# Clipped eight-wide attention: scores clipped first, the maximum taken from these, the subtraction on GpSimd

### Which function is being tuned?

```python
def _L0_xattn_ref(query, key_value, Wq, bq, Wk, bk, Wv, bv, Wo, bo):
    NUM_HEADS = 16
    CLAMP = 10000.0
    ...
    scale = D ** (-0.5)
    q = (query @ Wq + bq).reshape(B, Nq, H, D).transpose(0, 2, 1, 3)
    k = (key_value @ Wk + bk).reshape(B, Nkv, H, D).transpose(0, 2, 1, 3)
    v = (key_value @ Wv + bv).reshape(B, Nkv, H, D).transpose(0, 2, 1, 3)
    attn = jnp.einsum('bhqd,bhkd->bhqk', q, k) * scale
    attn = jnp.clip(attn, -CLAMP, CLAMP)
    attn = jax.nn.softmax(attn, axis=-1)
    ...
    x = jnp.einsum('bhqk,bhkd->bqhd', attn, v).reshape(B, Nq, Cq)
    return x @ Wo + bo
```

### What does the change do?

VectorE now clips the scores between both bounds, from PSUM to SBUF, and takes the maximum from the clipped scores in SBUF; the clamp of the maximum is gone. GpSimd's cap becomes the subtraction of the maximum, in place. The wait by which the next scores may overwrite the PSUM banks is on the clip instead of the shift. ScalarE takes the first half's exponential ahead of the copy of the second half of the batch before, as the other two attention stages do already. In these two (`clip` false) nothing else differs.

```diff
-                def cap(b, h):
+                def subtract_maximum(b, h):
                     u = 2 * b + h
-                    pool.wait_ge(shifted, u + 1)
-                    nc.gpsimd.tensor_scalar(sc[:, u % 4, :, :], sc[:, u % 4, :, :], 0.0, None, ALU.min).then_inc(capped, 1)
+                    pool.wait_ge(max_step, u + 1)
+                    nm = negmax[:, u % 4, :].rearrange("p (q a) -> p q a", a=1).broadcast_to([T, HALF, nk])
+                    nc.gpsimd.tensor_tensor(sc[:, u % 4, :, :], sc[:, u % 4, :, :], nm, ALU.add).then_inc(shifted, 1)
...
                    if clip:
-                        cap(t, 0)
+                        subtract_maximum(t, 0)
                     if spread_on_pool and t + 1 < B:
                         spread_keys(t + 1)
                     if clip:
-                        cap(t, 1)
+                        subtract_maximum(t, 1)
...
                    if b >= 1:
-                        pe.wait_ge(shifted, 2 * b)
+                        pe.wait_ge(clipped if clip else shifted, 2 * b)
...
-                    if clip:
-                        act.wait_ge(capped, u + 1)
-                    else:
-                        act.wait_ge(shifted, u + 1)
+                    act.wait_ge(shifted, u + 1)
...
-                    if t < B and not clip:
+                    if t < B:
                         exponential(t, 0)
                     if mixed and t + 3 < B:
                         mix_one(t + 3)
                     if 0 <= t - 1 < B:
                         copy_pT(t - 1, 1)
-                    if t < B and clip:
-                        exponential(t, 0)
...
+                def clip_scores(b, h):
+                    u = 2 * b + h
+                    dve.wait_ge(scored, b + 1)
+                    nc.vector.tensor_scalar(sc[:, u % 4, :, :].rearrange("p (a j) n -> p a (j n)", a=2),
+                                            core.psum[:, S_BANK + 2 * h:S_BANK + 2 * h + 2, 0:QUAD * nk],
+                                            CLAMP / scale, -CLAMP / scale, ALU.min, ALU.max).then_inc(clipped, 1)
+
                 def maximum(b, h):
                     u = 2 * b + h
-                    dve.wait_ge(scored, b + 1)
-                    if causal and h == 1:
-                        dve.wait_ge(hidden, b + 1)
-                    nc.vector.tensor_reduce(negmax[:, u % 4, :].rearrange("p (a j) -> p a j", a=2), scores(h), X_AXIS, ALU.max,
-                                            negate=True).then_inc(max_step, 1)
-
-                def clip_maximum(b, h):
+                    if clip:
+                        dve.wait_ge(clipped, u + 1)
+                        nc.vector.tensor_reduce(negmax[:, u % 4, :], sc[:, u % 4, :, :], X_AXIS, ALU.max, negate=True).then_inc(max_step, 1)
+                    else:
+                        dve.wait_ge(scored, b + 1)
+                        if causal and h == 1:
+                            dve.wait_ge(hidden, b + 1)
+                        nc.vector.tensor_reduce(negmax[:, u % 4, :].rearrange("p (a j) -> p a j", a=2), scores(h), X_AXIS, ALU.max,
+                                                negate=True).then_inc(max_step, 1)
+
+                def shift(b, h):
                     u = 2 * b + h
                     dve.wait_ge(max_step, u + 1)
-                    nc.vector.tensor_scalar(floor_at[:, u % 4, :], negmax[:, u % 4, :], CLAMP / scale, -CLAMP / scale, ALU.min, ALU.max).then_inc(max_clipped, 1)
-
-                def shift(b, h):
-                    u = 2 * b + h
+                    nm = negmax[:, u % 4, :].rearrange("p (a j z) -> p a j z", a=2, z=1).broadcast_to([T, 2, QUAD, nk])
+                    nc.vector.tensor_tensor(sc[:, u % 4, :, :].rearrange("p (a j) n -> p a j n", a=2), scores(h), nm, ALU.add).then_inc(shifted, 1)
+
+                def softmax_in(b, h):
                     if clip:
-                        dve.wait_ge(max_clipped, u + 1)
-                        nm = floor_at[:, u % 4, :].rearrange("p (q a) -> p q a", a=1).broadcast_to([T, HALF, nk])
-                        nc.vector.scalar_tensor_tensor(out=sc[:, u % 4, :, :].rearrange("p (a j) n -> p a (j n)", a=2),
-                                                       in0=core.psum[:, S_BANK + 2 * h:S_BANK + 2 * h + 2, 0:QUAD * nk],
-                                                       scalar=-CLAMP / scale, in1=nm, op0=ALU.max, op1=ALU.add).then_inc(shifted, 1)
+                        clip_scores(b, h)
+                        maximum(b, h)
                     else:
-                        dve.wait_ge(max_step, u + 1)
-                        nm = negmax[:, u % 4, :].rearrange("p (a j z) -> p a j z", a=2, z=1).broadcast_to([T, 2, QUAD, nk])
-                        nc.vector.tensor_tensor(sc[:, u % 4, :, :].rearrange("p (a j) n -> p a j n", a=2), scores(h), nm, ALU.add).then_inc(shifted, 1)
+                        maximum(b, h)
+                        shift(b, h)
...
                    if t < B:
-                        maximum(t, 0)
-                        if clip:
-                            clip_maximum(t, 0)
-                        shift(t, 0)
+                        softmax_in(t, 0)
                     if not spread_on_pool and t + 1 < B:
                         bias_and_spread_keys(t + 1)
                     if t < B:
-                        maximum(t, 1)
-                        if clip:
-                            clip_maximum(t, 1)
-                        shift(t, 1)
+                        softmax_in(t, 1)
```

More of the change, by code:

```diff
@@ L747, in build_attention8 @@
         negmax = st.sb("negmax", [T, 4, HALF])
-        floor_at = st.sb("floor_at", [T, 4, HALF]) if clip else negmax
         oT = st.sb("oT", [QUAD * PAD, 2, NU, T])
@@ L760, in build_attention8 @@
         projected, q_done, k_copied, k_done, v_done = (st.sem(n) for n in ("projected", "q_done", "k_copied", "k_done", "v_done"))
-        scored, hidden, max_step, max_clipped, shifted, capped, p_ready, turned, pT_ready = (st.sem(n) for n in (
-            "scored", "hidden", "max_step", "max_clipped", "shifted", "capped", "p_ready", "turned", "pT_ready"))
+        scored, hidden, max_step, clipped, shifted, p_ready, turned, pT_ready = (st.sem(n) for n in (
+            "scored", "hidden", "max_step", "clipped", "shifted", "p_ready", "turned", "pT_ready"))
         weighed, oT_done, o_ready, den_step, recip_step, o_done = (st.sem(n) for n in (
```

### What does the profiler show before the change?

One profiled execution on the slowest core, in us unless ns is written; L12 is line 12 of the kernel. 1 busy time (PEld: TensorE's weight loads), 2 busy tenths in 40 slices (PEclk: granted clock), 3 DMA queues, 4 the chain that ended last, 5 costly groups with the idle time before them and its releaser, 6 DMA issues. The chain is left out here.

```text
span 1356.5 us, 27666 instructions
## 1 busy us (share of the span) xinstructions
PE 1126.4 (83%) x10230; PEld 886.8 (65%) x10231; DVE 1002.2 (74%) x2450; ACT 866.7 (64%) x1624; POOL 589.5 (43%) x572
## 2 busy tenths in 40 slices
PE   6748998855596679999979999999999827888886
PEld 3327776745435557777758888888888615666664
DVE  5937777666766659999955777777767737999996
ACT  5528888831154658888855666666666506888885
POOL 3967777722008723333330000000000066899994
PEclk9869999956598979999989999999999958999998
DMA  4000000001000020000000000000000000000000
GB/s 105 1 6 1 2 2 2 2 6 36 12 1 1 0 56 1 2 2 2 2 11 17 1 1 2 1 1 1 1 1 1 1 6 1 9 9 10 9 17 16
DMA packets 23222, 12.23 MB, mean 9 GB/s; under 512 B 8778, under 2 KB 22774, under 8 KB 23094
## 3 DMA queue, kind: packets, MB, share of 16 engines
q1 hardware_dynamic: 22518, 10.49, 3.2%
q10 hardware_dynamic: 576, 0.00, 0.0%
HBM read 8.39 MB, written 2.10 MB: 8 GB/s over the span
## 5 line engine op out<-in xcount | busy, mean ns | idle before, releaser
L1721 POOL TENSOR_TENSOR xattn_rstd<-xattn_ve,pow_half 128x1 f32<-128x1 f32 x32 | 17.6, 549 | 343.4 <-DVE xattn_ve L1952 343.4
L1915 DVE TENSOR_REDUCE xattn_negmax<-psum 128x4 f32<-128x308 f32 x128 | 61.2, 478 | 98.5 <-PE psum L1788 98.5
L838 POOL TENSOR_SCALAR xattn_sc<-xattn_sc 128x616 f32<-128x616 f32 x64 | 111.6, 1743 | 45.9 <-DVE xattn_sc L1113 45.9
L1856 ACT ACTIVATE xattn_uv<-psum 128x616 f32<-128x616 f32 x124 | 84.7, 683 | 41.4 <-PE psum L1765 41.4
L1861 ACT ACTIVATE xattn_sc<-xattn_sc 128x308 f32<-128x308 f32 x128 | 58.9, 460 | 64.3 <-DVE xattn_sc L1922 60.6
L1765 PE MATMUL psum<-ctxT,xattn_at 96*128 96x154 f32 x512 | 89.6, 297 | 1.5 <-DVE xattn_bt L1964 1.4
L1100 DVE TENSOR_REDUCE attn_negmax<-psum 128x8 f32<-128x1024 f32 x64 | 77.8, 1215 | 16.6 <-PE psum L915 16.6
L1788 PE MATMUL psum<-xattn_uv,xT 128*128 128x308 f32 x256 | 87.6, 423 | 0.9 <-DVE xattn_uv L1967 0.9
L1765 PE MATMUL psum<-ctxT,xattn_bt 96*128 96x154 f32 x512 | 87.9, 294 | 0.0
L1049 ACT ACTIVATE attn_pT<-psum 128x1024 f32<-128x1024 f32 x64 | 65.3, 1020 | 33.3 <-PE psum L933 33.3
L933 PE MATMUL psum<-ident,xattn_sc 128*77 128x128 f32 x512 | 71.1, 282 | 18.1 <-ACT xattn_sc L1044 17.7
(11 more groups left out here) (332 smaller groups left out, 3393.7 us busy)
## 6 DMA issues: line engine op xcount, KB each, us to landing
x<-in_x_dram SPq DMA_DIRECT2D x8, 256.0 KB, 4.5
out_dram<-x SPq DMA_DIRECT2D x8, 256.0 KB, 2.8
front_cin<-in_ctx_dram SPq DMA_DIRECT2D x4, 231.0 KB
w_gate<-in_L_ffn_w_gate_dram SPq DMA_DIRECT2D x1, 512.0 KB, 4.5
w_up<-in_L_ffn_w_fc_dram SPq DMA_DIRECT2D x1, 512.0 KB, 6.9
w_down<-in_L_ffn_w_proj_dram SPq DMA_DIRECT2D x2, 256.0 KB, 5.9
xattn_wq<-in_L_xattn_Wq_dram SPq DMA_DIRECT2D x1, 512.0 KB, 3.8
xattn_wo<-in_L_xattn_Wo_dram SPq DMA_DIRECT2D x1, 512.0 KB, 7.2
```

What stands on the lines that cost most here:

```text
L838: nc.gpsimd.tensor_scalar(sc[:, u % 4, :, :], sc[:, u % 4, :, :], 0.0, None, ALU.min).then_inc(capped, 1)
L1856: nc.scalar.activation(uv[:, n % 2, :, :, 2 * nk * j:2 * nk * (j + 1)], core.psum[:, bank:bank + 2, 0:WIDE].rearrange("p u (b k) -> p u b ...
L1915: nc.vector.tensor_reduce(negmax[:, u % 2, :], scores(u), X_AXIS, ALU.max, negate=True).then_inc(max_step, 1)
```

### How long did it take before?

| | |
|---|---|
| median of 3 runs | 1358.7 us |
| profiled execution: time, span | 1359.29 us, 1356.5 us |
| 150 to 200 us (inside the stage): PE, VectorE, ScalarE, GpSimd busy | 45.09, 36.54, 41.89, 37.10 us |
| granted TensorE clock there | 1.00 |
| VectorE maximum (L1100), 128x616 from PSUM | 793 ns, 64 times |
| VectorE clamp (L1106), 128x8 | 170 ns, 64 times |
| VectorE shift (L1113), 128x616 from PSUM | 799 ns, 64 times |
| GpSimd spreading of the keys (L844), 128x308 | 701 ns, 32 times |

### What was predicted before the run?

The prediction took the loop through ScalarE and TensorE to bind the clipped attention at about 5.1 us a batch, down from 5.47; 0.35 to 0.4 us over 31 repeats, 11 to 12 us, takes 1358.7 to 1347 us, range 1340 to 1354.

### Did it help?

New time over old: 0.9865, so faster.

The changed kernel takes 1341.1 us (1338.16 to 1343.29, 4 runs) beside 1359.38 us for the kernel before; the ratio is 0.9865, 95% interval 0.9834 to 0.9897. That is 18.3 us less, where 11.7 us were forecast (1347 us, range 1340 to 1354).

What follows compares the result with a forecast made beforehand.

Steps and rivals of the forecast that it cites:

- two loops of equal length: Clipped attention, steady part: the loop through GpSimd's cap and the one through ScalarE and TensorE both take 5.47 us a batch.
- a subtraction as dear as the cap: Case for GpSimd in the clipped attention: subtraction costs as much as the cap, period 5.27 us, time 1352.5 us.
- the loop through ScalarE falls by 0.35 to 0.4 us, to about 5.1, and binds: Clipped attention: the moved exponential uses ScalarE's 0.40 us idle time, so the turn starts some 0.35 us earlier.
- TensorE as the floor at 4.9 us: Clipped attention: TensorE idles only 0.55 us a batch, so 4.9 us is the least; reaching it gives 1342 us.
- the subtraction as the way to be slower: GpSimd's subtraction beside VectorE's maximum takes 2.3 us, first loop 5.8 us, about 1369 us; slower had chance 0.05.
- the change acts only in the clipped attention: Whole kernel: the function's other two calls keep instructions and order; head and tail of the clipped stage stay.

### Why was the prediction right about the side and short by a third?

**The main cause.** In the clipped attention TensorE waited in every batch for the first half's exponential, because ScalarE's list had it behind a copy that in turn waited for TensorE. The moved exponential breaks this loop: a batch went from 5.47 to 5.02 us, and over 31 repeats that is 14 of the 18.3 us measured. With everything else of the change kept and only the exponential put back, the batch took 5.47 us again and the whole kernel 1357.05 us beside 1359.06 for the kernel before. The prediction had this cause and said 1347 us, 1340 to 1354. The 1341.1 us measured lie near the fast end of that, because two misses add up: 2 to 3 us on this loop and 4 us in the stage behind.

**The rest of the change is worth nothing a batch alone and over half of the gain a batch together with the moved exponential.** With the moved exponential alone the kernel took 1352.23 us, 6.8 less, and a batch 5.30 us, because the loop of score, maximum, clamp, shift, cap, spreading of the keys and next score then set the pace. The clip ahead, without a clamp, brought a batch to 5.11 us (measured with the old cap instruction in the subtraction's place, 1344.41 us), and the shorter GpSimd instruction, 1216 instead of 1743 ns, to 5.02. So, taken in this order, of 0.45 us a batch 0.17 come from the order on ScalarE alone, 0.19 from the work taken out between score and subtraction, and 0.09 from the cheaper instruction. Another order would share it out otherwise: with the moved exponential and the cheaper instruction but the clamp kept, the loop through GpSimd would be an estimated 4.77 us (5.30 less the 0.53 between the two instructions) and no longer bind at 5.02. That was not run.

**Step: two loops of equal length.** The prediction held two loops, the one through VectorE's and GpSimd's work to the next score and the one through ScalarE's copy and exponential to the next turn, both to be 5.47 us. The one through GpSimd was 5.30. Of the 0.27 us between the spread keys and the score that used them, 0.16 was the score standing in TensorE's queue behind other work; with the exponential moved alone the same hop took 0.11 us. An interval that ends at an in-order engine holds that engine's queue, and a sum that closes on the period proves nothing, since every loop through the steady state closes on it. What the prediction built on this loop came out too long, by the 0.16 us and by what the subtraction took less than forecast: it said 4.8 to 5.0 us, and in the changed kernel score to spread keys takes 4.45 us, 4.56 with the hop of 0.11; for a subtraction as dear as the cap it forecast 5.27 us and 1352.5, and with the old cap instruction in its place a batch took 5.11 and the kernel 1344.41 us, with 3.9 us of the gain from the stage behind.

**Step: the loop through ScalarE falls by 0.35 to 0.4 us, to about 5.1, and binds.** It does bind, and the size was off: it fell by 0.45 us. The prediction let exponential and copy take their full 0.70 and 1.02 us after the copy ahead of them. In the trace of the changed kernel each of the two starts 0.10 to 0.11 us before its predecessor ends: that copy ends at 204.65, the exponential runs from 204.54 and the next copy from 205.15 to 206.16, which is 1.51 us and not 1.70. The rows of the kernel before show the overlap too: the copy from 208.35 ends at 209.37, and the exponential behind it starts at 209.27. The handoff to TensorE is 0.11 us instead of the 0.06 behind the exponential, so 0.1 us a batch and 2 to 3 us of the whole were missed. The Trainium skill's page "ScalarE: Activation LUTs" says, in "What ACT_TABLE_LOAD costs", that ScalarE's instructions overlap by some 93 ns when they run back to back; the trace agrees, with 0.10 to 0.11 us.

**Step: TensorE as the floor at 4.9 us.** No run contradicts it. With half of the first exponential left out, a batch took 4.94 us and TensorE was busy for 49.62 of 50 us; in the changed kernel it is 48.74. ScalarE's list still sets the pace at 5.02, and shortening it by 0.26 us gave 0.08 us a batch. For a batch at this floor the prediction gave 1342 us. That 1341.1 comes so close to it is chance: the batch is 5.02 us, by which the attention alone gives 1345, and the rest came from another stage.

**Step: the subtraction as the way to be slower.** The prediction's slow outcome, 1369 us, needed a subtraction of over 2 us. It takes 1216 ns, and VectorE's maximum beside it 795 ns from SBUF, where it took 793 ns from PSUM: no slowing of either is seen.

**Step: the change acts only in the clipped attention.** Some 4 us of the gain came from elsewhere. The closing stage behind the attention, whose instructions did not change, took 45.2 instead of 49.1 us. Over five variants of the kernel, attention and closing stage together give the measured difference within 0.8 us. In the changed kernel the granted clock of TensorE left 1.2 GHz within 9 us of that stage's start, in the kernel before only after 21 us, and a group of eight matmuls took 1.16 instead of 2.07 us. Over all six traces the eight such groups take 11.9 to 15.0 us, and the stage is the longer the more they take (45.2 us at 11.9 and 12.0, 46.3 and 46.4 at 14.1, 48.0 at 14.9, 49.1 at 15.0). Between the last two, which differ by 0.1 in their matmuls, the slower stage has one more predicated copy on VectorE that ran behind GpSimd's addition, three instead of two. This speaks for the clock as the larger part, but neither was varied alone. Each kernel was traced once, so whether the clock rises at the same place in every execution of it, and why it rose earlier, stays open. The times bear the gain out without the traces of this stage: by its interval the changed kernel takes 14.0 to 22.6 us less, which just reaches the 14.0 of the attention, and the kernel with the old cap instruction 12.6 to 17.1 us less, where its attention gave 10.8.

### What carries over to other kernels?

When TensorE's turn waits for ScalarE, look at what stands ahead of the awaited instruction in ScalarE's list and what that waits for; a swap of two instructions can break the loop where cheaper work on other engines gives nothing. Before one loop is said to be as long as the period, take from it the time in which its last step stood in an engine's queue. Expect a second loop close below the first: one part of a change can be worth nothing alone and over half of the gain together with another.

### What did the runs show of the hardware?

GpSimd's addition of a broadcast operand over 616 columns takes 1216 ns, the minimum with one constant over the same columns in place 1743 ns: the instruction with one tensor is the dearer one here.

The maximum over 616 columns takes 795 ns from SBUF and took 793 from PSUM. The Trainium skill's page "VectorE: DVE Perf Modes" gives, in its table of the errata, a fixed part of 58 cycles from SBUF and 120 from PSUM, by which the maximum would be an estimated 65 ns shorter from SBUF; the measurement differs, and it decides. The same section says that the SBUF row falls short of a measured copy, whose fixed part was some 150 cycles; by that the maximum would be an estimated 798 ns from SBUF, and the 795 ns agree.

VectorE's predicated copy of 512 columns takes 0.73 us, but 1.51 us where GpSimd's addition started 0.34 us ahead of it; where the copy started 0.06 us ahead, the addition took 1.77 instead of 1.26 us. The Trainium skill's page "SBUF — State Buffer" tells, in "SBUF: two separate sides", of a pair of ports that GpSimd's instructions and some of VectorE's share, among them those with two inputs from SBUF, and that the first to start holds for its whole instruction. The copy reads two tiles, mask and mean, and these two pairs of rows agree with that.
